# Loads kept to three or four in flight, biases repeated in DRAM, decoding steps dealt out anew

## The edit

From the load of the weights of v on, SyncE waits, before it issues a load, until an earlier one has landed, so that at most three or four are in flight; this goes on up to unit 10. The two biases that are added along the free axis lie in DRAM as 128 equal rows, where they were one row read by all partitions. Both lists of `FILLS` have new numbers. The instructions of the computing engines and their sizes are the same.

```diff
--- before.py
+++ after.py
@@ -41,6 +41,7 @@
 
 TILE = 3 * D
 HALVED = 4
+PACED = 11
 UNITS = [(0, 0, TILE // 4), (0, TILE // 4, TILE // 4), (0, TILE // 2, TILE // 2)]
 UNITS += [(tile, n * TILE // 2, TILE // 2) for tile in range(1, HALVED) for n in range(2)]
 UNITS += [(tile, 0, TILE) for tile in range(HALVED, MT - 1)]
@@ -165,11 +166,11 @@
 
 FILLS = {
     'act': [
-        0, 0, 12, 0, 9, 1, 1, 2, 1, 1, 6, 6, 5, 0, 2, 2, 5, 2, 0, 1, 3, 4, 6, 1, 3, 6, 3, 1, 9, 8, 2, 0,
+        1, 0, 11, 1, 6, 1, 0, 5, 0, 1, 6, 6, 5, 1, 3, 2, 5, 1, 1, 0, 5, 4, 5, 2, 3, 2, 4, 3, 12, 6, 0, 0, 0,
     ],
     'dve': [
-        0, 0, 0, 3, 0, 0, 1, 1, 0, 0, 0, 0, 2, 2, 0, 4, 0, 0, 0, 1, 0, 2, 0, 0, 3, 0, 0, 0, 1, 1, 0, 1, 1, 0,
-        3, 0, 3, 0, 4, 2, 5, 4, 3, 2, 3, 2, 5, 1, 8, 1,
+        0, 0, 0, 1, 1, 1, 0, 0, 0, 0, 0, 0, 5, 0, 0, 4, 0, 0, 0, 0, 0, 2, 0, 0, 4, 0, 0, 1, 0, 1, 1, 1, 1, 2,
+        2, 0, 3, 3, 3, 2, 2, 4, 1, 4, 2, 6, 3, 8, 0, 1, 0,
     ],
 }
 KEYED = ("q", 0), ("q", 1), ("q", 2), ("q", 3), ("k", 0), ("q", 4), ("k", 1), ("q", 5), ("k", 2), ("q", 6), ("k", 3), \
@@ -298,6 +299,9 @@
                 ks = slice(KT // 2 * half, KT // 2 * (half + 1))
                 sp.dma_start(wqk[:, 0, 0, ks], w_qk[0, 0, :, ks]).then_inc(first_loaded[half], 16)
 
+            def landed(signal):
+                sp.wait_ge(signal, 16)
+
             load_first(0)
             load_first(1)
             load_wqk(1)
@@ -313,23 +317,40 @@
             load_wqk(6)
             load_wqk(7)
             deq.load_codes(sp, 4)
+            landed(deq.codes_loaded[3])
             sp.dma_start(wv[:], w_t[0]).then_inc(wv_loaded, 16)
-            sp.dma_start(bv[:], b_v.to_broadcast([P, D])).then_inc(bv_loaded, 16)
+            landed(wqk_loaded[7])
+            sp.dma_start(bv[:], b_v).then_inc(bv_loaded, 16)
+            landed(deq.codes_loaded[4])
             deq.load_scales(sp, 1)
+            landed(wv_loaded)
             deq.load_scales(sp, 2)
+            landed(bv_loaded)
             deq.load_codes(sp, 5)
+            landed(deq.scales_loaded[1])
             deq.load_codes(sp, 6)
+            landed(deq.scales_loaded[2])
             deq.load_scales(sp, 3)
+            landed(deq.codes_loaded[5])
             deq.load_codes(sp, 7)
+            landed(deq.codes_loaded[6])
             deq.load_scales(sp, 4)
+            landed(deq.scales_loaded[3])
             deq.load_codes(sp, 8)
+            landed(deq.codes_loaded[7])
             sp.dma_start(wo[:], w_t[1]).then_inc(wo_loaded, 16)
+            landed(deq.codes_loaded[8])
             deq.load_scales(sp, 5)
-            sp.dma_start(bo[:], b_o.to_broadcast([P, D])).then_inc(bo_loaded, 16)
+            sp.dma_start(bo[:], b_o).then_inc(bo_loaded, 16)
+            landed(wo_loaded)
             sp.dma_start(y[:], x_tok).then_inc(tok_loaded, 16)
+            landed(deq.scales_loaded[5])
             deq.load_scales(sp, 6)
+            landed(tok_loaded)
             deq.load_codes(sp, 9)
+            landed(deq.scales_loaded[6])
             deq.load_scales(sp, 7)
+            landed(deq.codes_loaded[9])
             deq.load_codes(sp, 10)
             for u in range(8, len(UNITS)):
                 if u + 3 < len(UNITS):
@@ -337,7 +358,11 @@
                         sp.wait_ge(v_done, 2 * QT)
                     if UNITS[u + 3][0] == 11:
                         sp.wait_ge(pv_done, QUADS)
+                    if u < PACED:
+                        landed(deq.scales_loaded[u - 1])
                     deq.load_codes(sp, u + 3)
+                if u < PACED:
+                    landed(deq.codes_loaded[u + 2])
                 deq.load_scales(sp, u)
             sp.wait_ge(act_normed, 1)
             sp.dma_start(out[0], y[:, 0]).then_inc(stored, 16)
@@ -895,8 +920,8 @@
         "w_qk": qk.transpose(3, 0, 1, 2, 4),
         "w_t": np.stack([features(w) for w in (L0_attn_Wv, L0_attn_Wo)]),
         "b_qk": np.stack([np.asarray(b).reshape(KT, P).T for b in (L0_attn_bq, L0_attn_bk)], axis=2),
-        "b_v": np.asarray(L0_attn_bv).reshape(1, D),
-        "b_o": np.asarray(L0_attn_bo).reshape(1, D),
+        "b_v": np.repeat(np.asarray(L0_attn_bv).reshape(1, D), P, axis=0),
+        "b_o": np.repeat(np.asarray(L0_attn_bo).reshape(1, D), P, axis=0),
 
         "q_codes": np.concatenate([hidden_q(L0_ffn_gate_q), hidden_q(L0_ffn_up_q),
                                  np.asarray(L0_ffn_down_q).T.reshape(MT, P, D)], axis=2),
```

## The computation

```python
def dequant_nf4(q, absmax, shape):
    w = NF4_CODE[q.reshape(-1)]
    w = w.reshape(-1, BLOCK) * absmax[:, None]
    return w.reshape(shape)

# attention: q, k, v = x @ W.T + b, split in 32 heads
scores = jnp.einsum('bhqd,bhkd->bhqk', q, k) / math.sqrt(hd)
scores = jnp.where(causal, scores, -jnp.inf)
att = jax.nn.softmax(scores, axis=-1)
out = jnp.einsum('bhqk,bhkd->bhqd', att, v)
out = out.transpose(0, 2, 1, 3).reshape(b, l, d) @ Wo.T + bo

# feed-forward
g = jnp.einsum('bsh,mh->bsm', x, Wg)
u = jnp.einsum('bsh,mh->bsm', x, Wu)
h = jax.nn.silu(g) * u
ffn = jnp.einsum('bsm,hm->bsh', h, Wd)

x = _layernorm(x + attention(x))
x = _layernorm(x + ffn(x))
```

## Where the time went without the edit

| what | us |
|---|---|
| median of 3 runs | 154.78 |
| lowest, highest | 154.23, 157.42 |
| span of the profiled execution, slowest core (core 4) | 152.9 |
| shortest core in that execution (core 0) | 150.1 |
| TensorE busy | 140.6 (92%) |
| VectorE busy | 120.9 (79%) |
| ScalarE busy | 123.3 (81%) |

### Its profile

How to read it: one execution, slowest core, us unless ns; L and a number is a source line. 1 busy time by engine, 2 the same in 40 slices (tenths; PEclk the granted TensorE clock), 3 DMA queues, 4 the chain that set the end, 5 groups by cost and what they waited for, 6 DMA issues and landing times.

```text
span 152.9 us, 2726 instructions; the slowest of 8 cores (150.1 to 152.9 us)
## 1 busy us (share of the span) xinstructions
PE 140.6 (92%) x1058; PEld 101.9 (67%) x1058; DVE 120.9 (79%) x163; ACT 123.3 (81%) x145; POOL 22.0 (14%) x38
## 2 busy tenths in 40 slices
PE   7679999999989799999899999999999999999950
PEld 7578776855457456653797776687668767877640
DVE  2013988997999998967796998989998998868582
ACT  0059999799998759999799999999999899961231
POOL 7500000223069244301100000000000000000000
PEclk9999999999999999999999999999999999999997
DMA  3999999999999999910009373867076240000012
GB/s 114 171 283 283 348 255 148 323 291 361 177 362 326 320 371 326 330 40 0 4 3 400 106 316 130 307 250 259 15 274 206 68 144 0 2 0 0 0 44 93
DMA packets 8940, 28.48 MB, mean 186 GB/s; under 512 B 1120, under 2 KB 2144, under 8 KB 8672
## 3 DMA queue, kind: packets, MB, share of 16 engines
q1 hardware_dynamic: 8352, 27.66, 56.3%
q10 hardware_dynamic: 576, 0.66, 2.0%
HBM read 27.79 MB, written 0.52 MB: 185 GB/s over the span
## 4 chain that ended last, share of the span: by engine, by line
PE 60%; DVE 15%; DMA 10%; SPq 7%; issue 4%; ACT 1%; POOL 0%; DVEq 0%
PE ps_s L782 32%; PE ps_o L790 13%; DMA scales<-absmax 10%; PE ps_s L673 4%; DVE red L463 3%; DVE w_a L162 3%; SPq L295 3%; PE ps_o L730 3%; SPq L112 2%; PE ps_x L761 2%; DVE w_a L158 2%; DVE stats L513 1%; PE ps_x L744 1%; PE ps_o L660 1%; DVE stack_q L481 1%
## 5 line engine op out<-in xcount | busy, mean ns | idle before, releaser
L136 ACT ACTIVATE side<-side 128x1536 f32<-128x1536 f32 (+3 forms) x63 | 64.6, 1048 | 0.1
L782 PE MATMUL ps_s<-xt,w_a 128*128 128x256 f32 (+1 forms) x144 | 25.6, 333 | 0.3 <-ACT xt L429 0.3
L782 PEld LDWEIGHTS ps_s<-xt,w_a 128*128 128x128 f32 x144 | 22.5, 191 | 4.8 <-issue 2.7
L380 POOL TENSOR_SCALAR_AFFINE_SELECT pt<-pt 128x512 f32<-128x512 f32 x14 | 12.3, 902 | 40.1 <-ACT pt L424 40.1
L463 DVE TENSOR_REDUCE red<-ps_s 128x12 f32<-128x1536 f32 x8 | 14.0, 1752 | 2.8 <-PE ps_s L686 2.8
L151 DVE TENSOR_SCALAR side<-side 128x1536 f32<-128x1536 f32 (+3 forms) x21 | 15.6, 741 | 0.3 <-ACT side L136 0.3
L162 DVE SCALAR_TENSOR_TENSOR w_a<-w_a,scales 128x768 f32<-128x768 f32 (+2 forms) x12 | 14.3, 1194 | 0.5 <-DMA scales<-absmax 0.3
L424 ACT ACTIVATE pt<-ps_s 128x1536 f32<-128x1536 f32 x8 | 11.6, 1450 | 3.7 <-PE ps_s L673 3.4
L782 PE MATMUL ps_s<-xt,w_c 128*128 128x256 f32 x64 | 14.5, 379 | 0.0
L782 PEld LDWEIGHTS ps_s<-xt,w_c 128*128 128x128 f32 x64 | 12.2, 190 | 3.4 <-issue 1.9
L158 DVE SCALAR_TENSOR_TENSOR w_a<-w_a,side 128x768 f32<-128x768 f32 (+2 forms) x12 | 13.8, 1147 | 0.2
(11 more groups left out here) (112 smaller groups left out, 227.0 us busy)
## 6 DMA issues: line engine op xcount, KB each, us to landing
scales<-absmax SPq DMA_DIRECT2D x9, 768.0 KB, 5.3
w_c<-q_codes SPq DMA_DIRECT2D x4, 768.0 KB, 12.4
w_a<-q_codes SPq DMA_DIRECT2D x7, 384.0 KB, 17.2
scales<-absmax SPq DMA_DIRECT2D x7, 384.0 KB, 19.7
w_a<-q_codes SPq DMA_DIRECT2D x3, 768.0 KB, 21.8
wqk<-w_qk SPq DMA_DIRECT2D x7, 256.0 KB, 8.4
w_d<-q_codes SPq DMA_DIRECT2D x2, 768.0 KB, 7.5
wv<-w_t SPq DMA_DIRECT2D x1, 1024.0 KB, 13.0
```

Source lines behind the costliest of these rows:

```text
L136: self.nc.scalar.activation(to, of, ACT.Prelu, bias=bias, scale=scale, alpha=slope).then_inc(self.bent[chain, n], 1)
L380: nc.gpsimd.affine_select(out=cut, in_=cut, compare_op=ALU.is_ge, fill=0.0, base=0, pattern=[[0, GROUP], [1, P]], channel_multiplier=-1).t ...
L782: done = nc.tensor.matmul(gate_up_bank(j)[:, matrix, cols], slots(j)[:, start:start + P], xt[:, k, cols], start=k == 0, stop=k == KT - 1)
```

## Expected

Three engines were taken as nearly full from 14 to 74 us, then TensorE; 0.6 us of load waits plus 0.9 us behind VectorE less 0.7 us gave 0.8 us off 154.78: 154.0 us, between 152.2 and 155.7 us.

## On the chip

The kernel now needs 1.4% more time.

The changed kernel took 156.84 us in the median of 9 runs, against 154.80 us before in the same comparison. The ratio to before is 1.0137, with a 95% interval of 1.0095 to 1.0179: the change made the kernel about 2.1 us slower. Its slowest core is core 5 with a span of 155.8 us; the shortest is core 6 with 150.7 us.

A forecast was written before the change was run, and what follows sets the result against it.

The forecast's parts named there:

- The loads would land sooner, and the waits on them would go: From 14 to 74 us: ScalarE's 0.9 us and VectorE's 0.3 us load waits go, half reaching TensorE: 0.6 us gained.
- The new dealing would relieve the score reductions: In attention: less VectorE work ahead of the second and third reductions saves half of TensorE's 1.8 us waits, 0.9 us.
- One more step before the second stage costs 0.7 us: Before the second stage: one more 768-wide VectorE decoding step, some 1 us, takes back about 0.7 us.
- The second stage stays as it is: From 74 to 144 us: TensorE, busy 69.79 of 70.00 us, stays unchanged as long as weights come in time.
- The strongest way to the other side: Queue runs dry, narrow units' codes and scales late: about 3.5 us, to 158.3 us; chance of over 2% slower 0.07.

## Review

### Why the prediction was wrong

It forecast 154.0 us, a slight gain, between 152.2 and 155.7 us; measured were 156.84 us, and 1.0137 of before, which is outside that range though still within 2%, the band that had a chance of 0.81. The main cause is that the new list puts four decoding steps on VectorE ahead of the last score reduction, where three stood, in the stretch in which GpSimd adds the output bias. Its steps are stretched there from 0.55 to 0.96 us up to 1.2 to 2.0 us, the reduction comes up to 1.4 us late, TensorE stands idle for up to 1.9 us where it was 0.5 us, and on some cores its clock then falls to half for 3 to 4 us. With GpSimd's additions moved out of that stretch, and all four steps kept, the kernel took 1.0079 of before, beside 1.017 for the changed kernel in the same comparison. So this cause is worth about half of the loss; 0.3 us more is the second stage, and the rest is open. The slowest of eight cores sets the time, so a loss on one core is enough.

- **The loads would land sooner, and the waits on them would go.** It counted 0.6 us for this. The loads did land sooner: the scales took 4.1 us from issue to landing in place of 19.7 us. The waits of decoding steps on transfers were there on four of eight cores before, and on one of 14 after (0.4 us). But with the new lists on the loads of before no core had such a wait either, so their going is not shown to be due to the loads. The kernel with the new loads and biases and the old lists measured 0.998 of before (0.9933 to 1.0026): the 0.6 us would fit in that interval, but are not shown by it.
- **The new dealing would relieve the score reductions: 0.9 us of TensorE's 1.8 us of waits behind VectorE.** This is the step that failed. The 1.8 us in seven places were put down to the second and third reduction, where there was nothing to gain: from the first to the fourth reduction it was 10.26 us on all eight cores before, and it is the same after. Only behind the fourth did the cores differ: from the first to the fifth it was 16.64 us on three cores before and 16.7 to 17.7 us on the five others, and it is 16.64 us on all 14 after, but also on seven of eight with the loads alone and on six of eight with the lists alone. The list was not followed to the last reduction, where the entry goes from 3 to 4, and whose wait of 0.5 us was already the longest of the seven. There the sign turns: on core 5 after the change it is 1.57 us, and TensorE's waits behind VectorE rose from 1.8 to 2.8 us, while the six others stayed at 1.2 us: 1.0 us more in place of 0.9 us less. With the new lists alone the kernel took 1.0056 of before; with one of the four steps moved behind the last reduction it took 1.0086.
- **One more step before the second stage costs 0.7 us.** The number of steps was right (27 before the first gate product, 26 before the change), but not what a step costs where it was put. In that stretch of before, VectorE's rows of the same width already read 1.58 and 1.92 us where they read 0.96 us elsewhere. This was to be seen ahead: a step must be priced where it is put, with what GpSimd does beside it. The Trainium skill, page "SBUF — State Buffer", section "SBUF: two separate sides", says that VectorE and GpSimd share a pair of ports as an exclusive lock, which an operation of VectorE with two inputs in SBUF takes against one of GpSimd that reads SBUF. The trace agrees in that the two get in each other's way: with the additions moved away the same four steps took 3.4 us in place of 5.4 us. The step with one input was stretched as well, from 0.55 to 1.64 us.
- **The second stage stays as it is.** Missed by 0.3 us: 78.9 to 79.0 us from the first gate product to the end on every core, where it was 78.5 to 78.8 us. Two products on VectorE come late by the new lists. With the old lists from there on, and three steps ahead of the last reduction, it was 78.5 to 78.7 us again and the kernel took 1.0032 of before (0.9982 to 1.0081).
- **The clock.** The prediction named no cost of a lowered clock, and only its second stage was said to be at full clock. Over the executions counted, 23 of 80 cores of the changed kernel had a mean granted clock of 0.985 or less, and 9 of 304 before. Some of these can be from a fall at the start, between 8 and 12 us, which the profiles of three of the tried kernels show. In the two profiled executions of the changed kernel both such cores had it behind the idle that the late reduction leaves; with the lists alone two of three had. Of eight cores in all with an idle of 1.57 us or more there, the clock fell on four. The stretch from the first to the third normalisation of heads then took 11.2 to 11.6 us, and 9.4 to 9.8 us on the other cores of these two kernels, but for one with 10.4 us. The Trainium skill, page "TensorE: Matmul & The Clock Gate", section "Part 1: The HAM clock gate", says that the clock has two levels, 1.2 and 2.4 GHz, set by how busy the engine was; these cores agree, with 0.50 granted from 56 to 58 us on the slowest.
- **What lateness and clock are worth.** It is seen from the first score reduction to the first gate product, 58.9 to 60.2 us before. In the changed kernel it was 58.7 to 59.2 us on the cores with a reduction at most 0.5 us late (59.8 us on one with a pause, below), 59.7 to 60.0 us on three with one 1.1 to 1.3 us late and the clock held, and 61.8 us on the two whose clock fell. So the late reduction costs about 1 us on its core and the clock about 2 us more, and the first alone leaves the core within what was seen before. In each of the seven executions behind the ratio of 1.0137 at least one core had a lowered mean clock, and in five of them it was the slowest.
- **The strongest way to the other side was a queue running dry, with a price of 3.5 us.** The side was right, the mechanism was not: the share of busy transfer engines did fall from 1.00 to 0.77, but on 13 of 14 cores no decoding step waited for a load. What the paced loads did do is to delay one transfer, that of the input rows for GpSimd's additions, against the work around it: the additions began ahead of the last reduction but one on seven of 16 cores with the old loads (before and with the lists alone) and on one of 14 in the changed kernel. The last two reductions were over 7 us apart on six of these 14 cores, and on two of eight with the lists alone. That this is why the lists measured 0.6% alone and 1.4 to 1.7% with the loads is likely, not shown: the two intervals overlap, and no run moved only that arrival.

What stays open: the repaired kernels were not cheaper by the full sum. The kernel with one step moved behind the last reduction lies 0.86% above before, and only 0.3 us (0.2%) of that is the second stage. In the profiled executions of the kernels that have the new list entries of the start, 8 of 46 cores ended their first projection at 10.8 us or later, and none of 16 with the old entries (10.3 us at the latest); six of the eight show a clock of 0.57 to 0.67 between 8 and 12 us. Whether the new entries do this or chance was not tried. Another share may be pauses of TensorE that no wait explains: one of 2.10 us on core 0 of the changed kernel made its stretch from the first reduction to the first gate product 62.0 us at full clock, as long as where the clock fell.

### What to carry to other kernels

When work is dealt anew between waiting points, follow the list to every point whose result another engine awaits, not only to the first ones, and price each step by rows from the very stretch it goes to, GpSimd's work beside it included. A load that comes earlier or later without the fullest engines waiting for it still decides when another engine starts its own work, and with whom that collides. Where the slowest of eight cores sets the time, a loss need not strike every core: here two of 14 cores had both the idle and the fallen clock, and each was the slowest of its execution.

### What the runs showed of the hardware

- A decoding step of 768 columns on VectorE takes 0.96 us with two inputs and 0.55 us with one. Beside GpSimd additions it takes up to 2.0 and 1.64 us; beside a GpSimd masking step one with two inputs takes 1.27 us.
- A gap of 1.57 to 2.22 us on TensorE was followed by the half clock on four cores and not on four others, with gaps of 1.57, 1.84, 1.84 and 1.87 us. The length of the gap alone does not decide it.
- With at most three or four loads in flight, where there was no such limit, the share of busy time of the transfer engines from 14 to 52 us fell from 1.00 to 0.77 and the rate from 289 to 251 GB/s. Loads of 384 KB landed in 4 to 6 us in place of 17 to 20 us, and of 14 cores one had a decoding step that waited for a load (0.4 us).
- Within a batch of products TensorE sometimes pauses ahead of the last four, with nothing waited for that the profile shows. In the last weighing it was 0.20 us on core 4 before and 2.10 us on core 0 after the change; in the scores by key behind the last reduction it was 0.49 to 0.72 us on three cores before. It appears in kernels with either lists, and its cause was not tried.
